# Self-attention scores on quarters of TensorE's array, with value heads loaded in a new order

## The chip, the cores and the metric

The kernel runs on one core of a Trainium2 chip. The time is the device time of one execution in microseconds, lower is better. The core has five engines with queues of their own: TensorE (PE, with its weight loads shown apart as PEld), VectorE (DVE), ScalarE (ACT), GpSimd (POOL) and SyncE (SP, which issues most DMAs). They wait for one another through semaphores.

## What is computed

A block of three layers on `x` (16 sequences of 64 tokens, 256 wide) with a context of 16 x 256 tokens: cross-attention with 8 heads, causal self-attention with 16 heads of 16, and a mixture of 8 experts that pick 256 tokens each. The change is in the self-attention:

```python
qkv = (x @ W_qkv + b_qkv).reshape(b, s, h, 3 * hd)      # h = 16 heads, hd = 16, s = 64
q, k, v = qkv[..., :hd], qkv[..., hd:2 * hd], qkv[..., 2 * hd:]
logits = jnp.einsum('bshd,bkhd->bhsk', q, k) / np.sqrt(hd)
logits = jnp.where(mask[None, None, :, :], -jnp.inf, logits)
out = jnp.einsum('bhsk,bkhd->bshd', jax.nn.softmax(logits, axis=-1), v)
return out.reshape(b, s, d) @ W_out + b_out
```

## The kernel before

Two sequences make a pair of 128 tokens, so each layer runs eight rounds, one per pair. `schedule` writes each stage's loop: two rounds ahead, then a loop of two times two rounds, then two rounds behind. Everything is written out by hand for each engine; an engine works in its own order and waits for semaphores. In round n of the self-attention (`attn_step`) PE computes the scores of pair n (`attn_scores`), projects the queries and keys of pair n + 1 (`z1_transpose`, `qk_project`, `v_project`), finishes pair n - 1 (`ao_transpose`, `ao_project`), makes the gate logits of pair n - 2 (`h_transpose`, `gate_logits`) and multiplies pair n's probabilities by its values (`attn_values`, L649).

The scores of eight heads at a time are one matmul per sequence b: the queries of a group g of eight heads (`sqT[:, g]`, 128 features by 64 tokens) stand as weights, and the moving side is `bdk`, in which each head's keys fill 16 of the 128 rows and the rest is zero, 8 heads x 64 keys = 512 columns. The group g goes to the PSUM bank `S[g]`, rows 64b to 64b + 63. Ahead of it a bf16 matmul of `rep_id` by `causal` (L581) writes the mask into the bank. `bdk` is a product of the keys with `head_rows`, which is one where a row belongs to a head: DVE makes it for g = 0 (`block_keys`, L997) and POOL for g = 1 (`block_keys_low`, L1594), for the next pair, after ACT has set `sqT` and `skT` (L1341, L1339). DVE takes the row maximum of each bank and subtracts it (`attn_max`, L988 and L989), ACT takes the exponentials (L1347), PE transposes them (L657), ACT copies them out of PSUM (L1359). DVE also adds the values' bias (`attn_evac_v`, L1008), the residual (L1026), and makes `hh`, the next layer's normalised input (L1037), for which POOL computes one power (L1602), and `z1` (L980).

The weights of this stage, `sw` (queries, keys, values), `swo`, `bqk`, `bv`, `bo`, are loaded by SP in the cross-attention, between the loads of the fourth and the fifth pair of context (`load_pair`, L300 for ctx and L303 for its transpose). All these DMAs stand in one hardware queue. The transposed context is needed by ACT (`ctx_high`, L1276) before anything else of its round. The constant `head_rows` is made by POOL early, in some 10 us of small operations.

## Time and profile before

| what | us |
|---|---|
| median of 3 runs (lowest, highest) | 364.42 (364.29, 364.56) |
| profiled execution, whole | 365.93 |
| its span, first to last instruction | 364.2 |
| PE busy, share of the span | 324.7 (89%) |
| DVE busy, share of the span | 267.4 (73%) |
| first score matmul of the self-attention | 138.3 |
| last score matmul of the self-attention starts | 209.6 |
| all 64 score records (L583), busy | 39.6, 618 ns each |

A float32 matmul of the program stands in the trace as two records. Records of matmuls overlap, so their busy times cannot be added; what counts is from the start of one to the start of the next block. "issue" is time in which an engine waited for nothing that the profile shows. A shape such as "128*64 128x512" is the part of the array used (rows by columns) and the moving side (rows by columns).

### The profile page before, as it was taken

How to read it: one execution, taken by the hardware profiler on the slowest of the kernel's cores; microseconds unless marked ns; L12 is line 12 of the kernel's file. 1: busy time of each engine (PE TensorE's matmuls, PEld its weight loads, DVE VectorE, ACT ScalarE, POOL GpSimd, SP SyncE). 2: the span in 40 equal slices, each digit the busy share in tenths (PEclk: the TensorE clock that was granted, in tenths of full speed). 3: DMA queues.
4: the chain of work that ended last, by engine and by line, in shares of the span. 5: the costliest groups of instructions: out<-in, count | busy, mean ns of one | idle time of the engine just before them, and what ended most of it. 6: DMA issues, size and time to landing. Idle time of an engine off the chain costs nothing.

```text
span 364.2 us, 8556 instructions
## 1 busy us (share of the span) xinstructions
PE 324.7 (89%) x2913; PEld 265.5 (73%) x2924; DVE 267.4 (73%) x739; ACT 220.2 (60%) x437; POOL 178.0 (49%) x206
## 2 busy tenths in 40 slices
PE   8799898999999988899999976564999999999992
PEld 4587787888778766666666753132999999999991
DVE  3598786877878887789899756964497688776730
ACT  2458629576588577373534465200589888988770
POOL 2667845427244264344444305534435856675423
PEclk9999999999999999999999998998799999999998
DMA  6904475142111007700000010001809666967122
GB/s 212 376 22 145 67 228 146 16 133 95 49 29 31 2 0 238 255 31 30 30 29 14 31 43 31 0 1 44 275 16 291 185 191 231 267 167 197 19 31 29
DMA packets 27022, 38.47 MB, mean 106 GB/s; under 512 B 3568, under 2 KB 20464, under 8 KB 26992
## 3 DMA queue, kind: packets, MB, share of 16 engines
q1 hardware_dynamic: 23920, 33.88, 29.5%
q0 software_dynamic: 3072, 4.20, 6.1%
q8 instruction: 18, 0.29, 0.4%
q14 instruction: 12, 0.10, 0.1%
HBM read 33.86 MB, written 4.21 MB: 105 GB/s over the span
## 4 chain that ended last, share of the span: by engine, by line
PE 65%; DVE 13%; DMA 6%; issue 5%; ACT 5%; SPq 2%; POOL 1%; POOLq 1%; DVEq 0%; ACTq 0%
PE bank L787 4%; PE bank L772 4%; PE bank L788 4%; PE bank L789 4%; PE bank L774 4%; PE bank L600 4%; PE bank L773 4%; PE bank L583 3%; PE bank L476 3%; PE bank L465 3%; PE bank L488 3%; DVE over L1090 3%; DMA shared<-in_ctxT 2%; PE bank L442 2%; PE bank L649 2%
## 5 line engine op out<-in xcount | busy, mean ns | idle before, releaser
L1649 POOL DMA_INDIRECT out<-y,tok_out x16 | 29.6, 1852 | 39.8 <-ACT y L1422 37.7
L1167 DVE TENSOR_TENSOR hid_l<-bank,hid_h 128x512 fp32r<-128x512 f32 x32 | 22.1, 691 | 26.9 <-ACT bank L1450 26.9
L787 PE MATMUL bank<-w_h,hid_h 128*128 128x256 f32 x128 | 37.5, 293 | 0.3 <-DVE hid_l L1167 0.3
L1449 ACT ACTIVATE hid_h<-bank,b 128x256 fp32r<-128x256 f32 x64 | 32.1, 502 | 8.9 <-PE bank L774 8.9
L772 PE MATMUL bank<-exT_h,w_h 128*128 128x256 f32 x128 | 37.5, 293 | 0.0
L1594 POOL TENSOR_TENSOR arena<-skT,head_rows 128x512 f32<-128x512 f32 x16 | 20.1, 1276 | 34.6 <-ACT sqT L1341 34.6
L774 PE MATMUL bank<-exT_h,w_l 128*128 128x256 f32 x128 | 36.9, 288 | 0.0
L773 PE MATMUL bank<-exT_l,w_h 128*128 128x256 f32 x128 | 36.9, 288 | 0.0
L788 PE MATMUL bank<-w_l,hid_h 128*128 128x256 f32 x128 | 36.2, 283 | 0.0
L789 PE MATMUL bank<-w_h,hid_l 128*128 128x256 f32 x128 | 36.1, 282 | 0.0
L1243 ACT ACTIVATE arena<-arena,nmx 128x256 f32<-128x256 f32 x64 | 29.1, 504 | 10.7 <-DVE nmx L886 10.5
L1450 ACT ACTIVATE bank<-bank,b 128x256 f32<-128x256 f32 x64 | 30.4, 476 | 0.0
L1479 POOL TENSOR_TENSOR c_rstd<-c_veps,minus_half 128x4 f32<-128x4 f32 x8 | 8.2, 1030 | 35.4 <-DVE c_veps L838 35.3
L772 PEld LDWEIGHTS bank<-exT_h,w_h 128*128 128x128 f32 x128 | 25.3, 198 | 0.0
L773 PEld LDWEIGHTS bank<-exT_l,w_h 128*128 128x128 f32 x128 | 25.3, 198 | 0.0
L884 DVE TENSOR_SCALAR arena<-bank 128x512 f32<-128x512 f32 x32 | 21.9, 684 | 4.6 <-PE bank L465 4.2
L774 PEld LDWEIGHTS bank<-exT_h,w_l 128*128 128x128 f32 x128 | 25.2, 197 | 0.0
L787 PEld LDWEIGHTS bank<-w_h,hid_h 128*128 128x128 f32 x128 | 24.4, 191 | 1.1 <-DVE hid_l L1167 0.5
L1656 POOL TENSOR_TENSOR w_l<-shared,w_h 128x512 fp32r<-128x512 f32 x18 | 23.4, 1352 | 2.8 <-DVE thr L1116 2.1
L788 PEld LDWEIGHTS bank<-w_l,hid_h 128*128 128x128 f32 x128 | 24.5, 191 | 0.0
L789 PEld LDWEIGHTS bank<-w_h,hid_l 128*128 128x128 f32 x128 | 24.5, 191 | 0.0
L392 PE MATMUL bank<-idle_rows 128*128 128x512 bf16 x75 | 21.7, 425 | 1.6 <-DVE idle_rows L818 1.3
(242 smaller groups left out, 966.0 us busy)
## 6 DMA issues: line engine op xcount, KB each, us to landing
shared<-in_w SPq DMA_DIRECT2D x16, 1024.0 KB, 7.6
shared<-in_ctxT SPq DMA_DIRECT2D x8, 512.0 KB, 6.5
shared<-in_ctx SPq DMA_DIRECT2D x8, 512.0 KB, 6.0
shared<-rstd_dram SPq DMA_DIRECT2D x7, 256.0 KB, 5.1
b<-in_b SPq DMA_DIRECT2D x8, 128.0 KB, 4.1
out<-x SPq DMA_DIRECT2D x8, 128.0 KB, 1.7
h_dram<-hh SPq DMA_DIRECT2D x8, 128.0 KB, 1.7
sw<-in_sw SPq DMA_DIRECT2D x1, 768.0 KB, 7.4
```

What stands on the lines that cost most here:

```text
L772: mm(to, w1_h[u][:, c, cols], exT_h[:, c, :], start=(c == 0), stop=False)
L773: mm(to, w1_h[u][:, c, cols], exT_l[:, c, :], start=False, stop=False)
L774: last = mm(to, w1_l[u][:, c, cols], exT_h[:, c, :], start=False, stop=(c == DK - 1))
L787: mm(to, hid_h[:, f, cols], w2_h[u][:, f, :], start=(f == 0), stop=False)
L788: mm(to, hid_h[:, f, cols], w2_l[u][:, f, :], start=False, stop=False)
L789: last = mm(to, hid_l[:, f, cols], w2_h[u][:, f, :], start=False, stop=(f == FC - 1))
L1167: v.tensor_tensor(hid_l[:, fs, :], bank[k][:, :].rearrange("p (f n) -> p f n", f=2), hid_h[:, fs, :].bitcast(FP32), ALU.subtract).then_inc ...
L1243: last = a.activation(prob[:, h, :], prob[:, h, :], ACT.Exp, bias=nmx[:, h:h + 1])
L1449: a.activation(hid_h[:, f, :], features, ACT.Gelu, bias=bias)
L1450: last = a.activation(features, features, ACT.Gelu, bias=bias)
L1649: g.indirect_dma_start(out[:, :], bass.IndirectOffsetOnAxis(ap=tok_out[u][q][:, :], axis=0), y[u][q][:, :], None, compute_op=ALU.add).then ...
L1656: last = g.tensor_tensor(w1_l[u][:, :, cols], w1[u][:, :, cols], w1_h[u][:, :, cols].bitcast(FP32), ALU.subtract)
```

## The change

The scores of a head use only the 64 rows in which its features lie. `bdk` holds four heads' keys (256 columns) instead of eight: its upper 64 rows serve heads 0 to 3 of a group, its lower 64 rows heads 4 to 7. Upper rows go to bank `S[0]`, lower rows to `S[1]`, each with the group g in its own half of the columns. So a round has two masks first and then eight matmuls of 64 rows by 64 columns over 256 columns, where it had mask, two matmuls of 128 rows by 64 columns over 512, mask, two more. The semaphore for each bank is raised at the end of both groups, and POOL's half of the block keys is waited for ahead of the first mask. The heads stand in a new order in the banks (0 to 3 and 8 to 11, then 4 to 7 and 12 to 15), so the value columns of `sw`, the rows of `swo` and `bv` are loaded in that order, in more and smaller DMAs.

```diff
-W_ALL, WK_ALL, SW_ALL = 16 * 3, 16 * 3, 16 * 6
+W_ALL, WK_ALL, SW_ALL = 16 * 3, 16 * 3, 16 * 12
...
-ACONST, FCONST = 22, 1
+ACONST, FCONST = 24, 1
...
-        head_rows = sb("head_rows", [P, 8, SQ])
+        head_rows = sb("head_rows", [P, 4, SQ])
...
-        bdk = arena[:, 7, :].rearrange("p (g b h k) -> p g b h k", g=2, b=2, h=8)
+        bdk = arena[:, 7, 0:1024].rearrange("p (g b h k) -> p g b h k", g=2, b=2, h=4)
...
-            sp.dma_start(sw[:, :, :, :], t["sw"].rearrange("w (c p) n -> p w c n", p=P)).then_inc(sw_in, 16)
-            sp.dma_start(swo[:, :, :], t["swo"].rearrange("(c p) n -> p c n", p=P)).then_inc(sw_in, 16)
+            sp.dma_start(sw[:, 0:2, :, :], t["sw"][0:2].rearrange("w (c p) n -> p w c n", p=P)).then_inc(sw_in, 16)
+            for k in range(2):
+                for r in range(2):
+                    sp.dma_start(sw[:, 2, :, (2 * r + k) * 64:(2 * r + k + 1) * 64],
+                                 t["sw"][2].rearrange("(c p) n -> p c n", p=P)[:, :, (2 * k + r) * 64:(2 * k + r + 1) * 64]
+                                 ).then_inc(sw_in, 16)
+            for k in range(2):
+                sp.dma_start(swo[64 * k:64 * k + 64, :, :],
+                             t["swo"][k * P:(k + 1) * P, :].rearrange("(r x) n -> x r n", r=2)).then_inc(sw_in, 16)
...
-            for w, n in ((bv, "bv"), (bo, "bo")):
-                sp.dma_start(w[:, :], t[n].rearrange("(a n) -> a n", a=1).to_broadcast([P, D])).then_inc(sw_in, 16)
+            for k in range(2):
+                sp.dma_start(bv[:, :].rearrange("p (r g x) -> p r g x", r=2, g=2)[:, :, k, :],
+                             t["bv"].rearrange("(a g r x) -> a g r x", a=1, g=2, r=2)[:, k].to_broadcast([P, 2, 64])).then_inc(sw_in, 16)
+            sp.dma_start(bo[:, :], t["bo"].rearrange("(a n) -> a n", a=1).to_broadcast([P, D])).then_inc(sw_in, 16)
...
+                pe.wait_ge(bdk_low_set, n + 1)
+                for r in range(2):
+                    mm(S[r][:, :], rep_id[:, :], causal[:, :, :], start=True, stop=False)
                 for g in range(2):
-                    if g == 1:
-                        pe.wait_ge(bdk_low_set, n + 1)
-                    mm(S[g][:, :], rep_id[:, :], causal[:, :, :], start=True, stop=False)
                     for b in range(2):
-                        last = mm(S[g][64 * b:64 * b + 64, :], sqT[:, g, 64 * b:64 * b + 64], bdk[:, g, b, :, :],
-                                  start=False, stop=True)
-                    last.then_inc(as_mm, 1)
+                        for r in range(2):
+                            rows = slice(64 * r, 64 * r + 64)
+                            last = mm(S[r][64 * b:64 * b + 64, 4 * SQ * g:4 * SQ * (g + 1)],
+                                      sqT[rows, g, 64 * b:64 * b + 64], bdk[rows, g, b, :, :], start=False, stop=(g == 1))
+                            if g == 1 and b == 1:
+                                last.then_inc(as_mm, 1)
```

The products that build `bdk` on DVE (L997) and on POOL (L1594) broadcast to four heads instead of eight, and POOL makes `head_rows` with four selections of 64 rows by 256 columns instead of two of 128 by 512.

On TensorE, in a round of the loop, from the scores to the transposes of `hh` and `z1` behind them, before:

```order
341 L581 MATMUL bank<-causal,rep_id 128x512
342 L583 MATMUL bank<-arena,sqT 64x512 x2
343 L581 MATMUL bank<-causal,rep_id 128x512
344 L583 MATMUL bank<-arena,sqT 64x512 x2
345 L627 REGISTER_ALU
346 L630 MATMUL bank<-ident,hh 128x128 x2
347 L588 REGISTER_ALU
348 L591 MATMUL bank<-ident,z 128x128 x2
```

Now:

```order
337 L592 MATMUL bank<-causal,rep_id 128x512 x2
338 L598 MATMUL bank<-arena,sqT 64x256 x8
339 L643 REGISTER_ALU
340 L646 MATMUL bank<-ident,hh 128x128 x2
341 L604 REGISTER_ALU
342 L607 MATMUL bank<-ident,z 128x128 x2
```

The two masks stand together, the four score matmuls of 512 columns have become eight of 256, and what follows has kept its order.

On SyncE, between the normalisation rows of the third pair and the context of the fifth (`shared<-in_ctx` and `shared<-in_ctxT`), before:

```order
22 L315 DMA shared<-rstd_dram 128x512
23 L335 DMA sw<-in_sw 128x6x256
24 L336 DMA swo<-in_swo 128x2x256
25 L337 DMA wg<-in_wg 128x2x8
26 L338 DMA bqk<-in_bqk 128x4
27 L340 DMA bv<-in_bv 128x256
28 L340 DMA bo<-in_bo 128x256
29 L341 DMA b<-in_b 128x64
30 L342 UNCONDITIONAL_BRANCH
31 L342 ISA
32 L300 ISA
33 L300 DMA shared<-in_ctx 128x1024
```

and now:

```order
22 L316 DMA shared<-rstd_dram 128x512
23 L336 DMA sw<-in_sw 128x4x256
24 L340 DMA sw<-in_sw 128x2x64 x4
25 L344 DMA swo<-in_swo 64x2x256 x2
26 L346 DMA wg<-in_wg 128x2x8
27 L347 DMA bqk<-in_bqk 128x4
28 L350 DMA bv<-in_bv 128x2x64 x2
29 L352 DMA bo<-in_bo 128x256
30 L353 DMA b<-in_b 128x64
31 L354 UNCONDITIONAL_BRANCH
32 L354 ISA
33 L301 ISA
```

Six DMAs more stand ahead of the fifth pair's context, four of them with 64 columns of the value weights each.

## Rows read from the trace of the kernel before

**Rows 1.** Table by windows: start:end, length, busy of PE, PEld, DVE, ACT, POOL (instructions), clock, DMA.

```profile
180.00:200.00 20.00, 18.90 (x170) 13.47 (x168) 18.43 (x53) 8.25 (x20) 8.51 (x10) 1.00 0.08 26
```

**Rows 2.** Timeline of PE, one round: start, length, line, shapes, records, [idle before <-releaser].

```profile
168.10 1.08 PE L583 MATMUL bank<-arena,sqT 128*64 128x512 f32 x4 [0.25 <-issue]
169.12 0.39 PE L581 MATMUL bank<-causal,rep_id 128*128 128x512 bf16 x1
169.44 1.08 PE L583 MATMUL bank<-arena,sqT 128*64 128x512 f32 x4
170.44 0.44 PE L630 MATMUL bank<-ident,hh 128*128 128x128 f32 x2
...
176.65 1.13 PE L649 MATMUL bank<-vbd,probs 128*64 128x34 f32 x32
...
178.05 1.08 PE L583 MATMUL bank<-arena,sqT 128*64 128x512 f32 x4 [0.27 <-issue]
```

**Rows 3.** Timeline of PE's weight loads, the first mask of that round.

```profile
167.78 0.10 PEld L581 LDWEIGHTS bank<-causal,rep_id 128*128 128x128 bf16 x1
```

**Rows 4.** Timeline of DVE, self-attention.

```profile
150.08 0.69 DVE L988 TENSOR_REDUCE amx<-bank 128x8 f32<-128x512 f32 x1 [1.05 <-PE bank L583]
...
155.20 1.41 DVE L997 SCALAR_TENSOR_TENSOR arena<-bank,bqk,head_rows 128x512 f32<-128x512 f32 x2 [0.88 <-ACT sqT L1341]
...
160.00 0.41 DVE L1037 TENSOR_SCALAR hh<-x,f_negmean,f_rstd 128x256 f32<-128x256 f32 x1 [0.17 <-POOL f_rstd L1602]
...
169.65 0.41 DVE L1037 TENSOR_SCALAR hh<-x,f_negmean,f_rstd 128x256 f32<-128x256 f32 x1
...
199.16 0.41 DVE L1037 TENSOR_SCALAR hh<-x,f_negmean,f_rstd 128x256 f32<-128x256 f32 x1
...
203.95 0.29 DVE L1041 COPY gate_row<-bank 128x128 f32<-128x128 f32 x1 [1.41 <-PE bank L640]
...
209.42 0.68 DVE L988 TENSOR_REDUCE amx<-bank 128x8 f32<-128x512 f32 x1
```

**Rows 5.** Timeline of PE, the cross-attention's scores and what follows.

```profile
66.59 1.14 PE L465 MATMUL bank<-shared,bdq 64*128 64x256 f32 x8
67.65 0.44 PE L421 MATMUL bank<-ident,zq 128*128 128x128 f32 x2
```

**Rows 6.** Chain that ended last: start, length, what.

```profile
40.01 0.43 SPq L335
...
41.06 1.71 SPq L337
42.82 1.30 SPq L338
...
46.83 7.64 DMA shared<-in_ctxT
```

**Rows 7.** Timeline of ACT, behind that load.

```profile
54.90 1.05 ACT L1276 CAST ctxT_h<-shared 128x1024 fp32r<-128x1024 f32 x1 [5.29 <-DMA shared<-in_ctxT]
```

**Rows 8.** Timeline of PE, behind that work of ACT.

```profile
57.57 0.66 PE L476 MATMUL bank<-ident,arena 128*128 128x128 f32 x4 [1.02 <-ACT arena L1243]
```

**Rows 9.** Groups by form, self-attention: out<-in, shapes, count | busy us, mean ns | idle before.

```profile
L989 DVE TENSOR_TENSOR probs<-bank,amx 128x512 f32<-128x512 f32 x16 | 11.1, 691 | 0.6
...
L997 DVE SCALAR_TENSOR_TENSOR arena<-bank,bqk,head_rows 128x512 f32<-128x512 f32 x14 | 9.9, 745 | 1.2 <-ACT sqT L1341 1.1
...
L1026 DVE TENSOR_TENSOR x<-bank,arena 128x256 f32<-128x256 f32 x8 | 3.4, 425 | 3.9 <-PE bank L623 3.7
```

**Rows 10.** DMA packets, 46.0 to 46.5 us; last: share of 16 engines.

```profile
DMA packets 192, 0.19 MB, mean 383 GB/s; under 512 B 5, under 2 KB 192, under 8 KB 192
...
q1 hardware_dynamic: 192, 0.19, 108.4%
```

**Rows 11.** DMA packets, 48.0 to 48.5 us.

```profile
DMA packets 216, 0.09 MB, mean 178 GB/s; under 512 B 150, under 2 KB 212, under 8 KB 216
...
q1 hardware_dynamic: 216, 0.09, 75.7%
```

More of the change, by code:

```diff
@@ L997, in block_keys @@
                     last = v.scalar_tensor_tensor(
-                        bdk[:, 0, b, :, :], R[1][:, o:o + 64].rearrange("p (a k) -> p a k", a=1).to_broadcast([P, 8, SQ]),
+                        bdk[:, 0, b, :, :], R[1][:, o:o + 64].rearrange("p (a k) -> p a k", a=1).to_broadcast([P, 4, SQ]),
                         bqk[:, 1, 0:1], head_rows[:, :, :], ALU.add, ALU.mult)
@@ L1544, in xattn_first @@
                 fill(head_rows[:, :, :], 1.0)
-                pick(head_rows[:, :, :], ALU.is_ge, 0, [[-16, 8], [0, SQ]], 1, 0.0)
-                pick(head_rows[:, :, :], ALU.is_ge, 15, [[16, 8], [0, SQ]], -1, 0.0)
+                for r in range(2):
+                    pick(head_rows[64 * r:64 * r + 64, :, :], ALU.is_ge, 0, [[-16, 4], [0, SQ]], 1, 0.0)
+                    pick(head_rows[64 * r:64 * r + 64, :, :], ALU.is_ge, 15, [[16, 4], [0, SQ]], -1, 0.0)
                 fill(causal[:, :, :], 0.0)
@@ L1595, in block_keys_low @@
                         bdk[:, 1, b, :, :],
-                        skT[:, 64 * b:64 * b + 64].rearrange("p (a k) -> p a k", a=1).to_broadcast([P, 8, SQ]),
+                        skT[:, 64 * b:64 * b + 64].rearrange("p (a k) -> p a k", a=1).to_broadcast([P, 4, SQ]),
                         head_rows[:, :, :], ALU.mult)
```

## Prediction

> **What bounds the kernel now.** The change touches two places: the self-attention stage, some 138 to 222 us, and the load of its weights, issued at 40 us in the middle of the cross-attention. I read the table by windows first, to see who is full in the stage: in twenty microseconds of it TensorE (PE) is busy 18.90 and VectorE (DVE) 18.43 [rows 1]. So two engines are candidates, and one round of the loop must be read on both. On PE the score block of a round goes from the first mask's weight load at 167.78 [rows 3] to the next transpose at 170.44: mask, four score records in 1.02 us, mask, four records in 1.00 us, together 2.66 us. After it come the projections, the transposes and the values at 176.65, and the next scores start at 178.05, 9.95 us after those at 168.10 [rows 2]. On DVE a round from hh to hh takes 9.65 us (160.00 to 169.65), and 9.84 us in the mean of the next three (to 199.16), where it starts to run ahead of PE [rows 4]. PE is thus the slower by 0.1 to 0.3 us and sets the stage, but with very little in hand: that is what the reader should see there, since what PE saves beyond that is worth only what DVE saves too.
>
> The second place is in the chain that ended last. It runs through SyncE's (SP's) weight loads from 40.01 us on, and then for 7.64 us through the load of the fifth pair's transposed context, which stands in the same queue behind them [rows 6]. ScalarE waited 5.29 us for it, and PE 1.02 us at 57.57 for what ScalarE did next [rows 7, 8]. PE already waits there, so every further 0.1 us in that queue is 0.1 us of the result.
>
> **The score block.** It becomes two masks in a row and then eight f32 matmuls of 64 rows by 64 columns over 256 columns. Before, the four records of a block are two matmuls of two records each; each matmul streams 512 columns, and the two, on the two column halves, ran together: start to next block is 1.02 us for both [rows 2]. The cross-attention's scores are the other division: two row halves into two banks, four matmuls of 256 columns in eight records, and the next instruction 1.06 us after the first (66.59 to 67.65) [rows 5]. So halving by columns and halving by rows each gives a pair that runs together; both at once stands in no row. If the four quarters run together, two sets of 256 columns take the time of one set of 512, so one block's 1.00 us instead of two. If only two do, the eight are twice the four of the cross-attention, 2 x 1.06 = 2.12 us at most, some 1.9 with one end of a block in place of two. If nothing overlaps they are twice that, 3.8 us. I take the quarters together: each row half then carries two column halves' moving data, as it did before. The Trainium skill, "TensorEngine Tiling (Array Packing)", section Tiling Modes, has the 64 by 64 form as four independent tiles; by it the block is the same 1.00 us.
>
> The masks: the first costs 0.32 us from its weight load to the first score (167.78 to 168.10), and so does the second (169.12 to 169.44) [rows 2, 3]; part of that is the change of tile form, which the second no longer pays, so 0.64 us for both is an upper bound. The new block is 0.64 + 1.00 = 1.64 us instead of 2.66: 1.02 us less on PE a round, and the round could take 8.93 us there.
>
> The added wait: PE now asks for GpSimd's block keys ahead of the first mask and no longer between the halves. Queued behind it are the scores, then the transposes for which ScalarE waits. It is covered: GpSimd's two products, done before the scores even now, since PE's gap there is put down to nothing on GpSimd [rows 2], become products of half the columns. Also both banks are complete only together. DVE takes bank 0 first; it reaches the maxima after hh and z1, so in a full round the banks are done long before. Only in round 1, where it waited 1.05 us for the scores [rows 4], and in the last does this matter.
>
> **The block keys.** DVE builds its half in two operations of 128x512, 745 ns each. The nearest rows for half the columns are 691 ns for 512 and 425 ns for 256 [rows 9], 0.27 us apart, so 2 x 0.27 = 0.53 us less a round. GpSimd saves more, but waits for ScalarE every round, and nothing waits for it. The constants on GpSimd change by a few small operations in an idle stretch; I count nothing.
>
> **The sum in the stage.** DVE's round becomes 9.65 - 0.53 = 9.12 us (9.31 by the mean of three), PE's could be 8.93: DVE sets the pace, and PE waits 0.2 to 0.4 us a round for hh. Followed round by round: the first round is set by DVE's constants and does not move. In round 1 the scores are ready 0.3 us later (one more mask ahead of them), but PE leaves them 1.02 us earlier, and the wait of DVE for sqT, 0.88 us at 155.20 [rows 4], shrinks by 0.5; with the shorter products, hh of round 2 is 1.03 us earlier. Four rounds at 0.53 us follow: hh of round 6, before at 199.16, is 3.15 us earlier. In round 6 DVE has less to do and waits for PE (1.41 us at 203.95 [rows 4]), so what counts is PE. It stood 0.38 us behind hh's end in round 3 (169.65 + 0.41 to 170.44 [rows 2, 4]) and 0.1 us more in each round after that, 0.7 in round 6; now it stands close behind: 3.8 us earlier. The last scores give back 0.3 us for the second mask and both banks are then complete at once, at about 205.5, where the maxima of the last round started at 209.42 [rows 4]. The stage ends **3.9 us** earlier.
>
> **The loads.** SP issues twelve DMAs ahead of the fifth pair where there were six. The value weights go in pieces of 64 columns, 256 bytes: 128 x 2 x 4 = 1024 of them in place of 256 rows of 1 KB; bv's row likewise in 512 in place of 128. The other weights move as many bytes in rows as long as before. So 1536 packets of 256 bytes stand where 384 of 1 KB were, and 6 x 16 small ones for the semaphores. Prices from half-microsecond windows: 192 packets of 1 KB held the 16 engines for 108.4% of 0.5 us, 45 ns each [rows 10]. In another window 216 packets, 150 of them under 512 bytes, took 75.7%, 6.06 us; less 62 of 1 KB (2.8 us) and the 4 larger (0.4 us) some 19 ns are left for a small one (16 to 256 bytes: wg, bqk, b1 and semaphores) [rows 11]. For 256 bytes the bounds are about 12 ns and 45 ns: at 45 the queue grows by (1536 x 45 - 384 x 45) / 16 = 3.2 us, with the semaphores 3.4; at 12 by about nothing. A straight line from a packet of almost nothing (15 ns) to 1 KB (45 ns) gives 22.5 ns: (1536 x 22.5 - 17280) / 16 = 1.1 us, with the semaphores **1.2 us**, which I take; it lies nearest to the row of small packets. All of it lies on the path. That SP issues longer costs nothing of its own: it already stood in front of a full queue (1.71 and 1.30 us for two small DMAs, where sw took 0.43) [rows 6].
>
> **Sum:** -3.9 + 1.2 = -2.7 us. The profiled execution took 365.93 us around a span of 364.2, so it would take 363.2; the median of the runs is 364.42, 1.5 below the profiled one, and becomes **361.7**.
>
> **Rivals.**
> (A) Small packets are dear. One mechanism: a piece of 256 bytes costs more than a row of 1 KB. It decides from (1536c - 17280) / 16 + 110 = 3900 ns, c = 51 ns; above 58 ns the kernel is slower by more than 0.2%. At twice the 45 ns of a 1 KB packet the queue grows by 7.7 us: 364.42 - 3.9 + 7.7 = 368.2. Against it: packets smaller still left only 19 ns each in the window above. The Trainium skill, "DMA: Bandwidth & Descriptors", section Specifications, speaks for it: transfers under 512 B are below line rate, since the engine reads, modifies and writes. By that rule this change would lose; the small packets of this trace do not show it, but they are not of 256 bytes read at a pitch of 1 KB.
> (B) The quarters run only two at a time, since one division at a time is all that the trace shows. The block is then 0.64 + 1.9 = 2.54 us, PE remains the bound and saves 0.12 us in each of seven rounds, 0.8 us, which the loads take back: 364.42 - 0.8 + 1.2 = 364.8, no change.
> (C) The quarters do not overlap at all: 0.64 + 3.8 = 4.44 us, 1.8 us more in each of eight rounds: 364.42 + 14.2 + 1.2 = 379.8. Only if row and column halves exclude one another.
> (D) The packets of 256 bytes cost 45 ns and one more wait appears in the tight loop (DVE waited for sqT in round 1 already [rows 4]), worth half the gain: 364.42 - 2.0 + 2.4 = 364.8.
>
> **How the numbers follow.** Forecast 0.64: from 360.5 (loads free) to 363.9 (45 ns a packet), centre 361.7. (A) 0.10, (B) 0.13, (C) 0.03, (D) 0.10. A measurement of this kernel tells 0.2%, 0.7 us, from no change. Faster by more than that: the forecast but for its dearest packets and a little of (B), 0.65. Within it: most of (B), half of (D), 0.17. Slower: (A), (C), the rest of (D), 0.18. The range takes in the forecast's bounds, less 0.5 us for a second mask that costs only its stream, and (B) with most of (D): 360.0 to 365.2.
>
> **What would show it.** Right: the score line's eight pairs of records with the next transpose 1.0 to 1.1 us after the first; rounds of about 9.1 us on both engines, with PE idle before the transpose of hh; block keys near 480 ns on DVE. The fifth pair's context landing 1 to 1.5 us later than 54.47, the wait at 57.57 longer by the same. The first score some 1.2 us later than 138.31 and the last maxima some 2.7 us earlier than 209.42. Wrong: a score block over 2 us (B, C); the context landing at 58 or later (A), which alone turns the sign; rounds that stay at 9.6 us with a short score block (D).

## The result, and the profile after

The changed kernel takes 359.67 us in the median (358.41 to 360.95) where the kernel before takes 364.43: 4.8 us less, a ratio of 0.9856 with a 95% interval of 0.9821 to 0.9891. The prediction said 361.7 in a range from 360.0 to 365.2. The direction is right; the time lies just outside the range, on the fast side.

The two profiled executions differ by 5.45 us (365.93 and 360.48, spans 364.2 and 358.7). Read at five marks of the program, the difference comes in four pieces:

| mark | before | after | shift | piece |
|---|---|---|---|---|
| first maxima of the self-attention (DVE) | 140.93 | 142.85 | +1.92 | loads: +1.9 |
| last maxima of the self-attention (DVE) | 209.42 | 207.11 | -2.31 | stage: -4.2 |
| first token numbers of the experts (DVE) | 246.06 | 243.68 | -2.38 | |
| first gather of the experts (POOL) | 249.55 | 245.01 | -4.54 | gather: -2.2 |
| end of the span | 364.2 | 358.7 | -5.5 | rest: -1.0 |

The prediction had a term for the first two pieces and none for the other two.

**The stage.** Timeline of PE after the change, the same round as in [rows 2], columns as there:

```profile
168.72 0.38 PE L592 MATMUL bank<-causal,rep_id 128*128 128x512 bf16 x1 [0.16 <-issue]
169.03 1.09 PE L598 MATMUL bank<-arena,sqT 64*64 64x256 f32 x16
170.30 0.44 PE L646 MATMUL bank<-ident,hh 128*128 128x128 f32 x2 [0.17 <-DVE hh L1053]
...
176.56 1.13 PE L665 MATMUL bank<-vbd,probs 128*64 128x34 f32 x32
178.00 0.38 PE L592 MATMUL bank<-causal,rep_id 128*128 128x512 bf16 x1 [0.31 <-issue]
```

Eight matmuls in 16 records stand where two blocks of four records stood. Here PE waits 0.17 us for hh behind them, so the block's length has to be read where nothing is waited for. Timeline of PE after, the first scores of the stage:

```profile
140.14 0.38 PE L592 MATMUL bank<-causal,rep_id 128*128 128x512 bf16 x1 [0.16 <-issue]
140.45 1.09 PE L598 MATMUL bank<-arena,sqT 64*64 64x256 f32 x16
141.47 0.44 PE L607 MATMUL bank<-ident,z 128*128 128x128 f32 x2
```

From 140.45 to 141.47 is 1.02 us for all eight: the four quarters run together. The weight load of the round's first mask stands 0.54 us ahead of the scores (PE's weight loads after):

```profile
168.49 0.11 PEld L592 LDWEIGHTS bank<-causal,rep_id 128*128 128x128 bf16 x2
169.03 0.42 PEld L598 LDWEIGHTS bank<-arena,sqT 64*64 64x64 f32 x12 [0.42 <-issue]
```

Two masks and the scores take 0.54 + 1.02 = 1.56 us, for which the prediction had 1.64 and the kernel before 2.66. The Trainium skill, "TensorEngine Tiling (Array Packing)", Tiling Modes, calls a 64 by 64 array four independent tiles; the trace agrees, 1.02 us for two passes of 256 columns.

Timeline of DVE after, the block keys and hh of four rounds (answers to [rows 4]):

```profile
156.45 0.88 DVE L1013 SCALAR_TENSOR_TENSOR arena<-bank,bqk,head_rows 128x256 f32<-128x256 f32 x2
...
160.71 0.41 DVE L1053 TENSOR_SCALAR hh<-x,f_negmean,f_rstd 128x256 f32<-128x256 f32 x1 [0.17 <-POOL f_rstd L1619]
...
169.83 0.41 DVE L1053 TENSOR_SCALAR hh<-x,f_negmean,f_rstd 128x256 f32<-128x256 f32 x1
...
197.65 0.41 DVE L1053 TENSOR_SCALAR hh<-x,f_negmean,f_rstd 128x256 f32<-128x256 f32 x1
```

The round from 160.71 to 169.83 is 9.12 us, as forecast. By form, in the stage, the block keys cost 475 ns each (before 745 [rows 9], forecast 480), and PE now waits 4.1 us in all for hh, where it waited 2.2 before:

```profile
L646 PE MATMUL bank<-ident,hh 128*128 128x128 f32 x16 | 3.5, 300 | 4.1 <-DVE hh L1053 4.1
```

```profile
L1013 DVE SCALAR_TENSOR_TENSOR arena<-bank,bqk,head_rows 128x256 f32<-128x256 f32 x16 | 7.0, 475 | 0.4 <-ACT sqT L1357 0.3
```

DVE sets the rounds. In the table by windows, in the twenty microseconds of [rows 1], PE is down from 18.90 to 18.55 and DVE stands at 18.38:

```profile
180.00:200.00 20.00, 18.55 (x194) 14.63 (x196) 18.38 (x54) 9.36 (x24) 6.33 (x10) 1.00 0.10 34
```

**The loads.** The chain of waits after has the same shape as [rows 6], but SyncE comes later to the fifth pair's transposed context: it is issued at 48.69 instead of 46.83, and from there to its landing only 6.92 us pass instead of 7.64.

```profile
40.36 0.51 SPq L340
...
40.91 1.13 SPq L340
...
48.07 0.35 SPq L301
...
48.69 6.92 DMA shared<-in_ctxT
```

ACT and PE behind it (timelines after, answers to [rows 7, 8]):

```profile
56.03 1.04 ACT L1292 CAST ctxT_h<-shared 128x1024 fp32r<-128x1024 f32 x1 [7.07 <-DMA shared<-in_ctxT]
```

```profile
58.70 0.66 PE L488 MATMUL bank<-ident,arena 128*128 128x128 f32 x4 [2.79 <-ACT arena L1259]
```

PE waits 2.79 us where it waited 1.02. Once the load is issued, the queue is not what holds it. Table by windows after, the last two columns are the DMA engines' share and GB/s:

```profile
48.00:49.00 1.00, 1.00 (x21) 0.67 (x20) 1.00 (x4) 0.37 (x1) 0.00 (x0) 1.00 0.56 98
49.00:50.00 1.00, 1.00 (x42) 1.00 (x40) 1.00 (x4) 0.00 (x0) 0.00 (x0) 1.00 0.24 39
50.00:51.00 1.00, 1.00 (x24) 0.92 (x22) 0.81 (x7) 0.00 (x0) 0.00 (x0) 1.00 0.40 124
```

Between 49 and 51 us the 16 engines are busy 0.24 and 0.40 of the time: the small packets are through, and the context's have hardly begun.

The cast starts 1.13 us later than before (56.03 for 54.90), the first maxima 1.92. The rest is lost right behind PE's wait, where the granted clock falls. Table by windows after, the column ahead of the DMA's is the clock (0.50 is 1.2 GHz):

```profile
57.00:59.00 2.00, 0.30 (x3) 0.30 (x4) 1.63 (x3) 2.00 (x7) 1.85 (x1) 1.00 0.72 157
59.00:61.00 2.00, 2.00 (x9) 1.65 (x8) 0.00 (x0) 2.00 (x6) 0.50 (x1) 0.63 0.91 354
61.00:63.00 2.00, 2.00 (x8) 1.63 (x7) 0.69 (x1) 1.02 (x3) 0.00 (x0) 0.52 0.39 149
```

and in `two_picks_fewer`, which has the same loads (experiment 9):

```profile
59.00:61.00 2.00, 2.00 (x13) 1.67 (x12) 0.03 (x1) 2.00 (x6) 0.56 (x1) 1.00 0.93 332
```

After the change, matmuls of 512 columns follow one another in this stretch after 0.43 us instead of 0.23, and ScalarE's next cast of a transposed context comes 2.7 us later than before (67.81 for 65.10); 0.8 us of that is won back by 96.8 us. `loads_only` and `twelve_long` have the same fall at this place, `two_picks_fewer` has not, though PE waits as long there (2.71 us), nor has any profile with six loads.

**The gather.** Behind the self-attention GpSimd gathers the first expert's tokens by their numbers. Timeline of POOL before, then after; the token numbers (`tok`) are ready at 246.06 + 0.20 before and 243.68 + 0.20 after:

```profile
249.55 1.32 POOL L1638 DMA_INDIRECT ex<-h_dram,tok  x1 [7.01 <-DVE tok L1154]
```

```profile
245.01 1.27 POOL L1655 DMA_INDIRECT ex<-h_dram,tok  x1 [4.85 <-issue]
```

From the start of DVE's cast to the gather are 3.49 us before and 1.33 us after. Nothing in the diff touches either instruction.

**The clock.** At the experts' start TensorE's granted clock falls to half in both. Windows before, then after, the column ahead of the DMA's is the clock:

```profile
250.00:254.00 4.00, 0.68 (x3) 0.29 (x4) 0.76 (x4) 0.37 (x1) 3.09 (x4) 0.85 0.22 66
254.00:258.00 4.00, 4.00 (x29) 3.09 (x30) 2.40 (x17) 0.37 (x1) 0.89 (x2) 0.50 0.61 150
258.00:262.00 4.00, 4.00 (x30) 4.00 (x29) 1.15 (x4) 2.69 (x8) 3.67 (x4) 0.79 1.05 388
```

```profile
246.00:250.00 4.00, 2.25 (x15) 0.99 (x12) 2.55 (x13) 0.53 (x2) 3.09 (x4) 1.00 0.32 95
250.00:254.00 4.00, 4.00 (x34) 3.80 (x32) 2.68 (x17) 0.53 (x2) 1.46 (x3) 0.58 0.65 207
254.00:258.00 4.00, 4.00 (x35) 4.00 (x34) 1.38 (x2) 3.87 (x12) 3.04 (x3) 0.99 1.05 373
```

Before, the clock stands at 0.50 to 0.85 over three of these windows, after a stretch in which PE was busy 0.68 of 4 us. After, only one window is low. The early gather alone does not bring that: `four_picks` (experiment 9) has it, and yet as long a low stretch as before, 114.9 us from the gather to the end of the span for 114.7.

### The profile page after: what moved, and what is told of

The parts are those of the page before. It is cut to its first block, busy times and chain, and to the rows that moved or that the text cites. A ratio compares the mean times of both kernels' runs of the same rounds, so it can differ in the third digit from the quotient of the medians.

```text
span 358.7 us, 8699 instructions
## 1 busy us (share of the span) xinstructions
PE 317.2 (88%) x2977; PEld 266.2 (74%) x2988; DVE 263.0 (73%) x739; ACT 220.2 (61%) x437; POOL 169.3 (47%) x208
## 4 chain that ended last, share of the span: by engine, by line
PE 56%; DVE 13%; issue 13%; POOL 5%; ACT 4%; DMA 4%; SPq 3%; POOLq 1%; DVEq 0%; ACTq 0%
PE bank L803 4%; PE bank L788 4%; PE bank L805 4%; PE bank L804 4%; PE bank L790 4%; PE bank L789 4%; PE bank L488 4%; PE bank L477 3%; PE bank L500 3%; DVE over L1106 3%; PE bank L454 2%; DMA shared<-in_ctxT 2%; PE bank L442 2%; PE bank L443 2%; PE bank L444 2%
## 5 line engine op out<-in xcount | busy, mean ns | idle before, releaser
L1611 POOL TENSOR_TENSOR arena<-skT,head_rows 128x256 f32<-128x256 f32 x16 | 11.3, 729 | 34.0 <-ACT sqT L1357 34.0
L902 DVE TENSOR_REDUCE nmx<-arena 128x2 f32<-128x512 f32 x32 | 21.9, 686 | 1.1
```

## The experiments

Five questions: what the changed loads cost, and why; whether the quarters or the shorter keys shorten the stage; where the gather's 2.2 us come from; whether the order of the quarters matters; what version is best. The kernel before was timed again beside each set (median 365.16, 364.27, 364.83 and 364.45 us); ratios are to those. Of every kernel the profile gives the same marks, which sort it better than its total does.

**1. The loads alone** (`loads_only`): before, with the twelve loads. The scores are as before, so its output mixes heads; only its time counts.

```diff
-W_ALL, WK_ALL, SW_ALL = 16 * 3, 16 * 3, 16 * 6
+W_ALL, WK_ALL, SW_ALL = 16 * 3, 16 * 3, 16 * 12
...
-            sp.dma_start(sw[:, :, :, :], t["sw"].rearrange("w (c p) n -> p w c n", p=P)).then_inc(sw_in, 16)
-            sp.dma_start(swo[:, :, :], t["swo"].rearrange("(c p) n -> p c n", p=P)).then_inc(sw_in, 16)
+            sp.dma_start(sw[:, 0:2, :, :], t["sw"][0:2].rearrange("w (c p) n -> p w c n", p=P)).then_inc(sw_in, 16)
...
```

> The kernel before with only the new loads (value weights in 256-byte pieces, swo in two, bv in two); the scores are as before, so the output mixes heads up. In the changed kernel's trace the self-attention begins 1.9 us later than before. If the loads alone do that: 366.3 us, the fifth pair's context landing about 55.6 instead of 54.5. Rival (the late start has another cause, such as the constants on GpSimd): 364.4.

368.26 us, ratio 1.0096 (1.0068 to 1.0124): 3.1 us more in the medians, where 1.9 were expected. In the profiles the first maxima come at 142.85, as in the changed kernel, and the gather, the last maxima and the end are late by 1.9 to 2.1 us. So in the profiles the loads and the rest of the change add up; the medians put a higher price on the loads.

**2. The change with the old loads** (`host_order`): the value columns, the rows of `swo` and `bv` are laid out in the new head order before the launch, and the six old loads stand.

```diff
-        "sw": heads.transpose(2, 0, 1, 3).reshape(3, D, D), "swo": a["L0_attn_W_out"],
+        "sw": _np.concatenate([qkv[:2], qkv[2:, :, order]]).reshape(3, D, D),
+        "swo": a["L0_attn_W_out"].reshape(AH, AD, D)[order].reshape(D, D),
```

> The changed kernel with the six loads of before; the head order of the value weights, of swo and of bv is laid out ahead of the launch, so the output is the reference's. If the small pieces cost 1.9 us: 357.8 us, self-attention beginning at 138.1. If the loads are free in the end (a wait further down takes it back): 359.7. Whether the 3.2 us that the changed kernel gains behind the self-attention are still there is open; without them 361.

355.83 us, ratio 0.9771 (0.9734 to 0.9809). First maxima at 139.78, last at 204.05: the stage is 64.27 us, as in the changed kernel (64.26).

**3. The loads behind the context's** (`loads_late`: the changed kernel; `before_loads_late`: the one before): SyncE issues the stage's weights after its loop over the pairs.

```diff
+            with sp.Fori(1, 3) as i:
+                load_pair(2 * i + 2, 0)
...
             sp.dma_start(sw[:, 0:2, :, :], t["sw"][0:2].rearrange("w (c p) n -> p w c n", p=P)).then_inc(sw_in, 16)
...
-            with sp.Fori(1, 3) as i:
-                load_pair(2 * i + 2, 0)
...
```

> The changed kernel with its twelve loads moved behind SyncE's loop of context loads, ahead of the last spread_rstd: nothing of them stands in front of the fifth pair's context any more. If the queue is the cause, the waits at 57 us (2.79 us on TensorE) go and the kernel beats the one with host order by a further microsecond: 356 to 357. If the context is bound by its own transfer: 358 to 360, as the order of the loads then doesn't matter. They could delay the last pair's normalisation rows, which stand behind them: then about 360.

> The kernel before with its six loads moved to the same place. If the queue in front of the fifth context costs what the chain shows (1.02 us of TensorE's waiting and a little more): 362.5 to 363.4. If not: 364.4. The part behind the self-attention starts at another time here; if the first gather's start then moves by other amounts than the rest, the gain there hangs on the time of arrival and not on the score change.

356.11 us, ratio 0.9759 (0.9728 to 0.9791), and 363.62 us, ratio 0.9967 (0.9949 to 0.9984). The first maxima come at 138.48 and 138.85. With `host_late` (experiment 4, 139.56) the three kernels with their loads behind the loop have 138.96 in the mean. With the six loads in their old place eight profiles had 139.21 to 140.93, mean 140.07, so even those cost about 1 us there, and the twelve (mean 142.34) some 3.4; behind the loop twelve cost no more than six. Between the two kernels of this pair, whose loads are hidden alike, the rest of the change is worth 7.5 us in the medians. Their profiled spans differ by 7.8 (362.1 and 354.3): 4.3 in the stage (68.51 to 64.26), 2.2 at the gather, 1.3 behind it.

**4. Both** (`host_late`): host order, six loads behind the loop.

> Host order and the six loads behind the loop of context loads: the self-attention should begin 2.1 to 2.5 us earlier than before (host order alone: 1.2), 354.5 to 355. If host order alone already met the bound of the context's own transfer: 355.8.

358.22 us, ratio 0.9828 (0.9764 to 0.9891). The first maxima are 0.2 us earlier than in `host_order` (139.56 for 139.78), where the expectation had about 1, and the total is no better: the two remedies are in the main for the same loss. Its four times spread over 356.5 to 360.4.

**5. Twelve DMAs with long packets, and short packets in few DMAs** (`twelve_long`, `eight_short`). Both are the kernel before. The first cuts the loads by partitions into twelve DMAs, all packets 1 KB. The second has 1024 packets of 256 bytes in two DMAs, eight in all; it loads values of other rows, so only its time counts.

```diff
+            for j in range(4):
+                sp.dma_start(sw[32 * j:32 * j + 32, 2, :, :],
+                             t["sw"][2].rearrange("(c p) n -> p c n", p=P)[32 * j:32 * j + 32]).then_inc(sw_in, 16)
```

```diff
+            for j in range(2):
+                sp.dma_start(sw[64 * j:64 * j + 64, 2, :, :].rearrange("p c (b x) -> p (c b) x", x=64),
+                             t["sw"].rearrange("w (j p) n -> p (w j) n", p=64)[:, 4 * j:4 * j + 8, 0:64]).then_inc(sw_in, 16)
```

> The kernel before with its six loads of the stage's weights cut into twelve DMAs at the same places in SyncE's order as in the changed kernel, but by partitions: value weights in four DMAs of 32 rows of each half, swo in two, bv in two. Every packet stays 1 KB, every byte goes where it went. The trace of the changed loads had the fifth pair's ctxT issued 1.9 us later (48.69 for 46.83) and 0.7 us faster from issue to landing, with the 16 DMA engines only 0.24 and 0.40 busy at 49 and 50 us. Theory: it is SyncE's issuing of twelve DMAs that costs, not the packets. Then this kernel issues ctxT at some 48 us or later, ScalarE's cast of it starts near 56.0, the first maxima come near 142.5, and the median is 2 us above before. Rival: it is the 256-byte packets, which fill the queue and hold SyncE back; then ctxT is issued near 46.8, the cast starts at 53 to 55, and the median is that of before.

> The kernel before with the value weights in 1024 packets of 256 bytes, as many as in the changed kernel, but in two DMAs instead of four (eight DMAs in all ahead of the fifth pair, with twelve in the changed kernel and six before); swo and bv as before. The values are then those of other rows of the weights, which changes results and no duration. Theory (the number of DMAs that SyncE issues): ctxT is issued some 0.6 us later than before, the cast starts near 54.5, the median is up to 0.7 us above before. Rival (packets of 256 bytes): two thirds of the packets of 256 bytes and so most of the loss, the cast near 55.5, the median 1.5 us above.

367.21 us, ratio 1.0084 (1.0058 to 1.011), and 367.11 us, ratio 1.0071 (1.0041 to 1.0101; its seven times lie in two groups, 365.2 to 365.5 and 367.1 to 368.2, and the profiled one is the lowest). ScalarE's cast starts at 55.27 and 55.35, the first maxima at 142.38 and 141.04; the maxima are 1.3 us apart with casts 0.1 apart, and only the first of the two profiles has the low clock at 59 us. Timeline of SyncE's DMA issues in `twelve_long` (start, length, tile, count):

```profile
40.10 2.52 SPq L337 DMA_DIRECT2D sw<-in_sw  x4
42.67 1.39 SPq L340 DMA_DIRECT2D swo<-in_swo  x2
...
48.56 0.39 SPq L303 DMA_DIRECT2D shared<-in_ctxT  x1
```

and in `eight_short`:

```profile
40.19 2.23 SPq L337 DMA_DIRECT2D sw<-in_sw  x2
...
48.32 0.39 SPq L303 DMA_DIRECT2D shared<-in_ctxT  x1
```

Two things follow. Short packets are not needed for the loss: twelve DMAs with packets of 1 KB make SyncE just as late (48.56 for 48.69) and cost as much. And they are enough for it: with two DMAs more than before, 1024 short packets hold SyncE for 2.23 us over two DMAs, and it comes to the context at 48.32. What is common to all is SyncE's place: with six long loads it issued the transposed context at 45.50 to 46.84 us in eight profiles; with the changed loads at 48.69, 48.79 and 48.74. My theory, that only the number of DMAs counts, holds for the first kernel and falls with the second; how SyncE's 0.5 to 1.1 us for one DMA divide between its own work and a full queue stays open.

**6. Wide keys** (`wide_keys`): `host_order` with quarter scores, but block keys of 512 columns a product as before, of which the scores read the first 256 of each.

```diff
-        head_rows = sb("head_rows", [P, 4, SQ])
+        head_rows = sb("head_rows", [P, 8, SQ])
...
-                                      sqT[rows, g, 64 * b:64 * b + 64], bdk[rows, g, b, :, :], start=False, stop=(g == 1))
+                                      sqT[rows, g, 64 * b:64 * b + 64], bdk[rows, g, b, 0:4, :], start=False, stop=(g == 1))
```

> The kernel with host order, but VectorE and GpSimd build block keys of 512 columns again (the upper four heads' columns are made and not read). If VectorE sets the round, each of rounds 1 to 6 is 0.4 us longer (745 against 475 ns, twice: 0.54), the last maxima 2.5 to 3 us later than with host order, 358.5 in all. If TensorE sets it, nothing moves: 355.8.

359.69 us, ratio 0.9842 (0.9795 to 0.9888). DVE's round is 9.65 us again:

```profile
158.94 0.41 DVE L1042 TENSOR_SCALAR hh<-x,f_negmean,f_rstd 128x256 f32<-128x256 f32 x1 [0.17 <-POOL f_rstd L1608]
...
163.93 1.40 DVE L1002 SCALAR_TENSOR_TENSOR arena<-bank,bqk,head_rows 128x512 f32<-128x512 f32 x2
...
168.59 0.41 DVE L1042 TENSOR_SCALAR hh<-x,f_negmean,f_rstd 128x256 f32<-128x256 f32 x1
```

From first to last maxima it takes 67.18 us, where the kernel before takes 68.49 and the quarters with narrow keys 64.27. PE waits 6.3 us for hh in this stage, for 4.1 in the changed kernel, and 0.6 us for GpSimd's keys, which are wide again too. So quarters alone are worth 1.3 us, and halving the products another 2.9, by these waits nearly all of it through VectorE. The headline of the change is on TensorE; two thirds of the stage's gain come only with VectorE's shorter work. What the shorter products would give without the quarters was not run.

**7. Masks first** (`masks_first`): before, with only the order changed: GpSimd's keys waited for first, both masks, then both groups in the old form.

```diff
+                pe.wait_ge(bdk_low_set, n + 1)
                 for g in range(2):
-                    if g == 1:
-                        pe.wait_ge(bdk_low_set, n + 1)
                     mm(S[g][:, :], rep_id[:, :], causal[:, :, :], start=True, stop=False)
+                for g in range(2):
```

> The kernel before with both masks and the wait for GpSimd's keys ahead of the score matmuls, which stay 128 rows by 64 columns over 512. The quarters are the only part missing on TensorE. A block then takes 0.32 + 0.32 + 1.9 = 2.5 us against 2.66 of before and 1.6 of the changed one: 363 to 364.4. If it was the grouping of the masks and not the quarters that shortened the block: 361.

363.96 us, ratio 0.9982 (0.9957 to 1.0007), which can't be told from no change. The stage takes 67.61 us, 0.9 less than before. The earlier wait for GpSimd's keys shows no cost, and the score blocks stand closer (timeline of PE):

```profile
166.63 0.38 PE L580 MATMUL bank<-causal,rep_id 128*128 128x512 bf16 x1 [0.16 <-issue]
166.94 1.94 PE L583 MATMUL bank<-arena,sqT 128*64 128x512 f32 x8
168.81 0.44 PE L630 MATMUL bank<-ident,hh 128*128 128x128 f32 x2
```

The eight records take 1.87 us. Of the 1.3 us that quarters give without narrower keys, the mere order gives 0.9.

**8. Order of the quarters** (`rows_outer`): `host_order` with both sequences of the upper rows ahead of the lower rows.

```diff
-                    for b in range(2):
-                        for r in range(2):
+                    for r in range(2):
+                        for b in range(2):
```

> The changed kernel with the head order laid out before the launch (old six loads) and the eight quarter matmuls in another order: within each group of heads both sequences of the upper rows first, then both of the lower rows. If four quarters are independent, or a column pair and a row pair both overlap, the block still takes 1.0 us from the first score matmul to the next transpose, and the time is that of the kernel with the host order, 355.8. If only matmuls on different rows that follow each other at once overlap, the block grows to some 2 us, TensorE sets the round again (9.9 us), and the time is some 3 to 4 us longer.

357.58 us (355.15 to 359.62), ratio 0.982 (0.9784 to 0.9857). Timeline of PE, the first scores:

```profile
136.81 1.09 PE L587 MATMUL bank<-arena,sqT 64*64 64x256 f32 x16
137.83 0.44 PE L596 MATMUL bank<-ident,z 128*128 128x128 f32 x2
```

1.02 us and a stage of 64.25: the order does not matter, column neighbours run together as row neighbours do.

**9. GpSimd's instructions** (`four_picks`, `one_fill_more`, `two_picks_fewer`). The changed kernel makes `head_rows` with two more instructions on GpSimd. `four_picks` is the kernel before with four selections of 64 rows in place of two, same values; `one_fill_more` the kernel before with the fill in two halves; `two_picks_fewer` the changed kernel with two selections left out, by which its scores mix heads; only its time counts.

```diff
-                pick(head_rows[:, :, :], ALU.is_ge, 0, [[-16, 8], [0, SQ]], 1, 0.0)
-                pick(head_rows[:, :, :], ALU.is_ge, 15, [[16, 8], [0, SQ]], -1, 0.0)
+                for r in range(2):
+                    pick(head_rows[64 * r:64 * r + 64, :, :], ALU.is_ge, 64 * r, [[-16, 8], [0, SQ]], 1, 0.0)
+                    pick(head_rows[64 * r:64 * r + 64, :, :], ALU.is_ge, 15 - 64 * r, [[16, 8], [0, SQ]], -1, 0.0)
```

> The kernel before, with head_rows made by four selections of 64 rows instead of two of 128 (same values), so that GpSimd has as many instructions as the changed kernel ahead of the expert layer. The changed kernel's first gather starts 1.3 us behind its token numbers, that of before 3.5 us behind. If GpSimd's instruction count (the place of the gather's code in what it has loaded) sets that: the gather starts about 247.4 instead of 249.6 and the kernel takes 362.2 to 362.5. If the score change itself is the cause, on TensorE or in the memory: 364.4, gather at 249.6.

> The kernel before with the fill of head_rows in two halves of 64 rows: one instruction more on GpSimd, same values. If the placement of the code decides the first gather, one more may already be enough (1.3 us behind the token numbers, median near 362) or not (3.5 us, median as before); two more were enough. In either case the stage is as before: 9.6 us a round.

> The changed kernel without the second selection of each half of head_rows (the upper bound of a head's rows), so that GpSimd has as many instructions as before the change. head_rows is then one for all rows at or above a head's first, and the scores mix heads; nothing in the timing of the other operations hangs on the values. If the early first gather (1.3 us behind the token numbers instead of 3.5) comes from where GpSimd's two more instructions put the later ones: the gather is 3.5 us behind the token numbers again, and the median some 2.2 us above that of the changed kernel, near 362. If it comes from the shorter stage or from anything in the scores: 1.3 us behind, and the time of the changed kernel, near 359.7. The stage itself the same in both.

361.39 us, ratio 0.9895 (0.9853 to 0.9938); 364.93 us, ratio 0.9987 (0.9969 to 1.0005); 363.92 us, ratio 0.9975 (0.9954 to 0.9995). Timeline of POOL in `four_picks` (its token numbers at 244.65):

```profile
239.85 1.27 POOL L1663 TENSOR_TENSOR w_l<-shared,w_h 128x512 fp32r<-128x512 f32 x1 [2.15 <-DVE eq_bf L1128]
245.97 1.26 POOL L1639 DMA_INDIRECT ex<-h_dram,tok  x1 [4.85 <-issue]
```

and in `two_picks_fewer` (its token numbers at 243.27):

```profile
238.47 1.27 POOL L1678 TENSOR_TENSOR w_l<-shared,w_h 128x512 fp32r<-128x512 f32 x1 [2.14 <-DVE eq_bf L1144]
246.96 1.30 POOL L1654 DMA_INDIRECT ex<-h_dram,tok  x1 [7.22 <-DVE tok L1170]
```

Two instructions more on the kernel before bring the gather from 3.49 to 1.32 us behind the token numbers, with a stage of 68.51 us, unchanged. Two fewer on the changed kernel bring it back to 3.69, with a stage of 64.27, unchanged. One more does not help (3.36). Over sixteen profiles it is 1.32 or 1.33 us wherever the two instructions are there, and 3.36 to 3.70 wherever they are not; the scores, the loads and their time play no part.

In the medians the two instructions are worth more than these 2.2 us. `four_picks` is 2.9 us faster than before. `two_picks_fewer` was expected near 362 and took 363.92, only 0.9 us less than before in its set, where the changed kernel is 4.8 less: a difference of 3.9. Its profiled execution, 362.48, is one of its fastest, without the low clock at 59 us. What lies between 2.2 and 3.9 is no larger than what the stretch behind the gather varies by (112.2 to 114.9 us over the sixteen profiles, with the granted clock at the experts' start), and no run isolates it.

**10. The best version again** (`quarters_best`): the same kernel as `host_order`.

> The kernel with the host order again (quarter scores, six loads as before, heads of the value weights laid out in the new order before the launch), in more rounds: 355.8, ratio 0.977. Theory: the changed loads cost 1.9 us at the entry of the self-attention and about as much at the end, so it is 2 us or more ahead of the changed kernel.

358.06 us (357.08 to 358.25), ratio 0.9811 (0.9791 to 0.983). That is 2.2 us above the first time, and the two series barely overlap (355.50 to 357.81 the first). In the profiles 0.6 us of it stands at the first maxima (140.40 for 139.78), and the clock was low for some microseconds at the experts' start, where the first series' profile shows it at full speed. `loads_late` (356.11) needs no layout by the host and is as good; both are ahead of the changed kernel, by 1.6 to 3.8 us.

The marks together, from the profiles (first and last maxima, the stage between them, and the gather behind the token numbers):

| kernel | first | last | stage | gather |
|---|---|---|---|---|
| before | 140.93 | 209.42 | 68.49 | 3.49 |
| changed | 142.85 | 207.11 | 64.26 | 1.33 |
| loads_only | 142.85 | 211.35 | 68.50 | 3.49 |
| before_loads_late | 138.85 | 207.36 | 68.51 | 3.48 |
| four_picks | 139.97 | 208.48 | 68.51 | 1.32 |
| masks_first | 139.82 | 207.43 | 67.61 | 3.64 |
| wide_keys | 140.54 | 207.72 | 67.18 | 1.33 |
| host_order | 139.78 | 204.05 | 64.27 | 1.33 |
| two_picks_fewer | 141.33 | 205.60 | 64.27 | 3.69 |
| loads_late | 138.48 | 202.74 | 64.26 | 1.33 |
| host_late | 139.56 | 203.82 | 64.26 | 1.33 |

## Why the prediction was right and where it was wrong

**What bounds the kernel: right.** DVE sets the rounds, PE waits for hh in the stage, and what PE saves beyond DVE's 0.53 us is idle time. `wide_keys` shows it: with the short score block and the long products the round is 9.65 us, the very number of before, and PE waits 6.3 us for hh.

**The score block: right.** Quarters together, 1.02 us; 1.56 us with both masks for 1.64. (B) and (C) fell with the first row of the trace, and `rows_outer` shows that no pairing matters.

**The added wait: right.** GpSimd's keys are there; `masks_first`, which has that wait without the quarters, shortens the stage by 0.9 us.

**The block keys and the rounds: right.** 475 ns for 480, 9.12 us for 9.12. The sum in the stage was 3.9 us and measured 4.2. The difference had built up by the sixth round: hh there stands at 197.65, which is 3.4 us earlier than before once the entry's 1.92 is taken out, for 3.15.

**The loads: the first step that failed.** It said "That SP issues longer costs nothing of its own: it already stood in front of a full queue", and charged 1.2 us through the packets' time alone. What the runs show in its place: SyncE reaches the context some 2.5 us later (48.74 for 46.26 in the mean), and `twelve_long` does the same (48.56) with no short packet in the pieces at all. The forecast landing, 1 to 1.5 us later than 54.47, was met at 55.61, but not by the path forecast: SyncE was 1.86 us later and that load 0.72 faster from issue to landing. That the two give the forecast's number is luck.

The second part of the miss is the clock, which the prediction does not name. PE's wait grew by 1.8 us, and behind it the granted clock fell to 0.63 and 0.52, in two of the three profiles with the changed loads. Against the mean of the eight profiles with six loads (first maxima at 140.07) the entry is 1.3 us late without the fall (141.33), which is the forecast, and 2.8 us late with it (142.85 twice). The pair of profiles shows 1.92 because the profile of before was itself the latest of its kind, and the median of `loads_only` rose by 3.1. Why the clock falls in one execution and not in another after a wait as long is not shown.

The Trainium skill, "Perfetto Trace Analysis", section "What DMA-bound means", tells two limits apart: the DMA engines, and the issuing engine's sequencer where its track is solid DMA slices. The chain of waits [rows 6] showed just such a solid track ahead of the context's load, and in the trace after it is longer, 48.69 for 46.83. Whether the track was solid by SyncE's own work or by the queue in front of it, the runs leave open.

**(A), dear small packets, fell.** In the half microsecond from 48.0 us after the change, 328 packets, 319 of them under 512 bytes, kept the 16 engines busy for 71.7%, 5.7 us, some 17 ns each. Read packet by packet from 39.5 to 49 us, the 1521 packets of 256 bytes took 20 ns each in the mean, where the prediction took 22.5: this price was right. A 1 KB packet holds 45 [rows 10]. The rule in the Trainium skill, "DMA: Bandwidth & Descriptors", Specifications, that transfers under 512 B are below line rate, agrees with the bytes (113 GB/s there); it did not make a packet of 256 bytes dearer than one of 1 KB.

**(D) did not come:** no new wait in the self-attention's loop beside the one forecast.

**What lay behind the stage: the step that is missing, and the larger miss.** The sum ended at the last maxima, as if the rest of the program moved as one. For the two instructions on GpSimd the prediction said "The constants on GpSimd change by a few small operations in an idle stretch; I count nothing." Their time is nothing; their place in the instruction stream was worth 2.2 us at the first gather (`four_picks`, `two_picks_fewer`) and 2.9 to 3.9 us in the medians, more than half of the net gain. The remaining 1.0 us of the profiles fits a shorter stretch at half clock at the experts' start; it differs between executions of one kernel, and it was not isolated by a run.

**The sum.** Predicted: -3.9 + 1.2 = -2.7. Measured on the profiles: -4.2 + 1.9 - 2.2 - 1.0 = -5.5. The medians differ by 4.8, since the changed kernel's profiled execution was 0.8 us above its median and the other 1.5. Without the two instructions (`two_picks_fewer`) the change gains 0.9 us instead of 4.8, not the 2.7 forecast: about what the stage (-4.2) and the loads by their median (+3.1) leave. So the forecast lay near the result because two misses of opposite sign, the loads' and the gather's, partly cancelled; that is luck. The range missed because it held no case in which something outside the two places moved.

## What to carry to other kernels

Look at both engines of a round before crediting one: the quarters freed 1.1 us a round on TensorE, of which only what VectorE also saved counted. When a load is cut into pieces, cost the issuing engine's track as well as the bytes: if it is solid DMA issues ahead of a transfer that somebody waits for, each further piece delays that transfer, and moving the pieces behind it (`loads_late`) takes the whole price away. Look also at what a longer wait does to TensorE's granted clock right behind it: here the fall cost some 1.5 us (first maxima at 142.85 for 141.33). After any change in the number of instructions of an engine, compare a fixed pair of marks far behind the change before believing the total: here two harmless instructions brought a gain of 2.2 us at one gather, and 2.9 to 3.9 in the medians, that has nothing to do with the idea tested.

## What the runs showed of the hardware that was not expected

**The gather's delay goes with the fetching of instructions.** The page of the profile lists these fetches as DMAs of their own (after):

```profile
q14 instruction: 12, 0.10, 0.1%
```

12 packets and 0.10 MB are some 8 KB each. Read packet by packet, in us:

```
kernel            two fetches at    token numbers   gather
before            244.5   247.5     246.06          249.55
loads_only        246.4   249.5     248.03          251.52
one_fill_more     243.8   246.7     245.36          248.72
two_picks_fewer   241.7   244.7     243.27          246.96
changed           240.1   242.1     243.68          245.01
four_picks        240.9   243.2     244.65          245.97
host_order        236.4   238.6     240.22          241.55
```

In the first four the second fetch begins some 1.4 us after the token numbers and the gather 2.0 to 2.3 us after the fetch; in the last three both fetches are over before the numbers are there, while GpSimd waits anyway. That suggests that the wait for the numbers stands on one side of a block's end and the gather on the other, and that two more instructions move the wait across. The runs show the two groups and the order of events; that the fetch holds the gather is inferred from them. The Trainium skill, "Advanced Engine Details and Errata", ISA Cache, speaks of a small instruction cache of two lines; fetches in pairs fit that. Its line is 16 KB; the packets of this queue are 8 KB, and what a line is here the trace does not settle.

**Array quarters.** Eight matmuls of 64x64 over 256 columns in f32 take 1.02 us, in either order of the quarters, and a mask matmul beside another mask costs less than one between two score blocks: 0.54 us for two in a row, for 2 x 0.32.

**Two different ways to be late on one queue.** Six more DMAs of long packets, and 1024 short packets in two more DMAs, each put SyncE 2 us back; both together (the changed kernel) put it back 2.5, not 4.
